# Sums over edge sources in the sheaf layer of a four-layer graph network: f32 one-hot products against bf16 one-hot rows of 784 with three-piece messages

### Which function is being tuned?

```python
xs, xd = x[src], x[dst]
def reflection(a, b):
    h = relu(concatenate([a, b], axis=1) @ W1.T + b1)       # 32 -> 64
    return h @ W2.T + b2                                    # 64 -> 16
def householder(v):
    vn = v / maximum(norm(v), 1e-12)
    return eye(d) - 2.0 * vn[:, :, None] * vn[:, None, :]
F_s, F_d = householder(reflection(xs, xd)), householder(reflection(xd, xs))
L_sd = -einsum('eki,ekj->eij', F_s, F_d)
deg = zeros(n).at[src].add(1).at[dst].add(1)
coef = 1 / sqrt(maximum(deg, 1e-5))[src] * 1 / sqrt(maximum(deg, 1e-5))[dst]
msg_s = coef[:, None] * einsum('eij,ej->ei', L_sd, xd)
msg_d = coef[:, None] * einsum('eji,ej->ei', L_sd, xs)
out = relu(x - zeros_like(x).at[src].add(msg_s) - zeros_like(x).at[dst].add(msg_d))
```

### What was edited?

The source number is split at 3 bits instead of 7: 8 low values times 16 features make the 128 columns of the weights (`wide`, now bf16, in three pieces whose sum is the f32 message), and a one-hot of the 784 high values (`hot_hi`, bf16) is what streams, in two halves of 392. Per edge column there are six bf16 products in place of two f32 ones. VectorE makes the three `wide` pieces of a half block (13 columns) at once, and one one-hot row of 784 for each column; ScalarE spreads the low digits. The scans of all features run as one, over transposed copies that ScalarE makes, with a zero between the features. A pair of columns is padded to 64 elements each, so that one transpose turns both, and the hidden layer of each reads its own 36 rows (at 0 and at 64) as its own product. The index copy moves from a DMA to GpSimd. After the last block the sums are turned and go through DRAM to come back node by node.

```diff
+NLO = P // D
+NHI = NP // NLO
...
-        NW = 4
+        NR = 4
+        PAIR = 64
+        HH = NHI // 2
...
-            got = [sbl(f"got{b}", [P, J, 2, T2]) for b in range(2)]
-            gT = [sbl(f"gT{q}", [P, 2 * P]) for q in range(2)]
+            begunT = [sbl(f"begunT{b}", [P, T2, J + 1]) for b in range(2)]
+            heldT = [sbl(f"heldT{b}", [P, T2, J + 1]) for b in range(2)]
+            got = [sbl(f"got{b}", [P, J, PAIR]) for b in range(2)]
+            gT = [sbl(f"gT{q}", [P, P]) for q in range(2)]
...
-            hot_lo = [sbl(f"hot_lo{q}", [P, JH, P]) for q in range(2)]
-            hot_hi = [sbl(f"hot_hi{q}", [P, JH, C]) for q in range(2)]
-            wide = [sbl(f"wide{q}", [P, C, D]) for q in range(NW)]
+            bits = sbl("bits", [P, NPIECE, JH, D], BF16)
+            lows = [sb(f"sheaf_lows{q}", [P, JH, P], BF16, banks) for q in range(2)]
+            hot_lo = sb("sheaf_hot_lo", [P, JH, P], BF16, banks)
+            wide = [[sb(f"sheaf_wide{b}{q}", [P, NPIECE, JH, P], BF16, banks) for q in range(2)] for b in range(2)]
+            hot_hi = [sb(f"sheaf_hot_hi{q}", [P, NHI], BF16, banks) for q in range(NR)]
...
                 @block.gpsimd
-                            turn_wait(e, s_idx[b], i * 16 + 16)
+                        if at.k >= 2:
+                            turn_wait(e, s_msg, at.of(1, -1))
+                        e.tensor_copy(idx[at.b][:, :], srci[:, at.cols()]).then_inc(s_idx, 1)
...
                     def turned(at, g):
-                        for j in range(2):
-                            mm = e.transpose(pg[q][0:2 * T2, j * P:(j + 1) * P],
-                                             got[at.b][:, 2 * g + j, :, :].rearrange("p t f -> p (t f)"), ident[:, :])
+                        e.transpose(pg[q][:, 0:P], got[at.b][:, 2 * g:2 * g + 2, :].rearrange("p t f -> p (t f)"),
+                                    ident[:, :]).then_inc(s_gT, 1)
                     def hidden(at, g):
-                        e.matmul(pz[q][:, 0:2 * P], Wz[:, :], gT[q][:, :], start=True, stop=True).then_inc(s_z, 1)
+                        for t in range(2):
+                            rows = slice(t * PAIR, t * PAIR + 2 * T2)
+                            e.matmul(pz[:, t * 512:t * 512 + P], Wz[rows, :], gT[q][rows, :],
+                                     start=True, stop=True).then_inc(s_z[t], 1)
...
                     def add(at, j):
-                        for k, (lo, hi) in enumerate(halves):
-                            mm = e.matmul(pacc[k][:, 0:(hi - lo) * D], hot_lo[half][:, col, :],
-                                          wide[(at.b * J + j) % NW][:, lo:hi, :].rearrange("p c f -> p (c f)"),
-                                          start=False, stop=False, skip_group_check=True)
+                        for part in range(NPIECE):
+                            for k in range(2):
+                                mm = e.matmul(pacc[k][:, 0:HH], wide[at.b][half][:, part, col, :],
+                                              hot_hi[(at.b * J + j) % NR][:, k * HH:(k + 1) * HH],
+                                              start=False, stop=False, skip_group_check=True)
...
                 @block.scalar
                     def low_digits(at, half):
-                            e.activation(hot_lo[half][:, j, :], iota_f[:, :], ACT.Square, scale=-1.0,
-                                         bias=src_lo[:, bass.ds(at.of(J, half * JH + j), 1)]).then_inc(s_sq, 1)
-                            e.activation(hot_lo[half][:, :, :], hot_lo[half][:, :, :], ACT.Relu, scale=-1.0,
-                                         bias=ones[:, 0:1]).then_inc(s_lo, 1)
+                        e.copy(lows[half][:, :, :],
+                               src_lo[:, bass.ds(at.of(J, half * JH), JH)][:, :, None].to_broadcast([P, JH, P])).then_inc(s_lows, 1)
+                    def begins(at):
+                        e.copy(same_h[:, :, 1:], same[:, None, at.cols()].to_broadcast([P, T2, J])).then_inc(s_begT_part, 1)
+                        e.copy(begunT[at.b][:, :, 1:], begun[at.b].rearrange("p j f -> p f j")).then_inc(s_begT, 1)
+                    def held(at):
+                        e.copy(got[at.b][:, :, T2:2 * T2], heldT[at.b][:, :, 1:].rearrange("p f j -> p j f")).then_inc(s_held, 1)
...
                 @block.vector
                     def hold(at):
-                        for f in range(T2):
-                            ch.do(e.tensor_tensor_scan(got[at.b][:, :, 1, f], same[:, at.cols()], begun[at.b][:, :, f],
-                                                       got[1 - at.b][:, J - 1, 1, f:f + 1], ALU.mult, ALU.add))
+                        ch.do(e.tensor_tensor_scan(rows(heldT[at.b]), rows(same_h), rows(begunT[at.b]), 0.0, ALU.mult, ALU.add))
-                    def widen(at, j):
+                    def choose(at, j):
                         e.wait_ge(s_acc, at.of(J, j + 1))
-                        e.tensor_tensor(wide[(at.b * J + j) % NW][:, :, :],
-                                        msg[at.b][:, j, 1, :][:, None, :].to_broadcast([P, C, D]),
-                                        hot_hi[half][:, col, :][:, :, None].to_broadcast([P, C, D]),
-                                        ALU.mult).then_inc(s_wide, 1)
+                        e.tensor_scalar(hot_hi[(at.b * J + j) % NR][:, :], number[:, :], src_hi[:, bass.ds(at.of(J, j), 1)], None,
+                                        ALU.is_equal).then_inc(s_hot, 1)
...
+                    def widened(at, half):
+                        def hot():
+                            return e.tensor_tensor(hot_lo[:, :, :], lows[half][:, :, :],
+                                                   low[:, None, :].to_broadcast([P, JH, P]), ALU.is_equal)
+                        def copied(part):
+                            return lambda: e.tensor_copy(bits[:, part, :, :], sent[:, :, :])
+                        def left(part):
+                            return lambda: e.tensor_tensor(out, sent[:, :, :], bits[:, part, :, :], ALU.subtract)
+                        def spread(part):
+                            return lambda: e.tensor_tensor(
+                                wide[at.b][half][:, part, :, :].rearrange("p j (t f) -> p j t f", t=NLO),
+                                bits[:, part, :, None, :].to_broadcast([P, JH, NLO, D]),
+                                hot_lo.rearrange("p j (t f) -> p j t f", t=NLO), ALU.mult)
+                        return [[copied(0), hot], [left(0)], [copied(1)], [left(1)], [spread(0), spread(1), spread(2)]]
```

More of the change, by code:

```diff
@@ L1314, in gnn_kernel @@
             banks = ExitStack()
[L1315 to L1322, removed]
+            part_i = sb("sheaf_part_i", [P, L], I32, banks)
+            lows = [sb(f"sheaf_lows{q}", [P, JH, P], BF16, banks) for q in range(2)]
+            hot_lo = sb("sheaf_hot_lo", [P, JH, P], BF16, banks)
+            wide = [[sb(f"sheaf_wide{b}{q}", [P, NPIECE, JH, P], BF16, banks) for q in range(2)] for b in range(2)]
+            hot_hi = [sb(f"sheaf_hot_hi{q}", [P, NHI], BF16, banks) for q in range(NR)]
+            turn = sb("sheaf_turn", [P, NHI], F32, banks)
+            back = sb("sheaf_back", [NHI // 7, 7, P], F32, banks)
+            pg, pv, pacc = ([ps(f"sheaf_{n}{q}", [P, 512], banks) for q in range(2)] for n in ("g", "v", "acc"))
+            pz = ps("sheaf_z", [P, 1024], banks)
+            s_v, s_w, s_one, s_pool, s_parts, s_gT, s_gTc, s_zc, s_used, s_vc, s_vfree, s_hot, s_acc, s_wide, s_lows = seml(
+                "v", "w", "one", "pool", "parts", "gT", "gTc", "zc", "used", "vc", "vfree", "hot", "acc", "wide", "lows")
+            s_lo, s_msg, s_idx, s_held, s_scan, s_begT, s_begT_part, s_run, s_same, s_out = seml(
+                "lo", "msg", "idx", "held", "scan", "begT", "begT_part", "run", "same", "out")
+            s_z = seml("z_even", "z_odd")
+            s_begun, s_got_l, s_got_r, s_st, s_kept = (seml(f"{n}0", f"{n}1") for n in ("begun", "got_l", "got_r", "st", "kept"))
+            s_got = (s_got_l, s_got_r)
             start_rows = starts.rearrange("(p l) f -> p l f", p=P)
@@ L1332, in _ @@
                     w1, w2 = a["L2_W1T"], a["L2_W2T"]
[L1333 to L1343, removed]
+                    for r0 in (0, PAIR):
+                        s, d, one = slice(r0, r0 + D), slice(r0 + T2, r0 + T2 + D), slice(r0 + D + 1, r0 + D + 2)
+                        for t, n in ((Wz[s, 0:H2], w1[0:D, :]), (Wz[d, 0:H2], w1[D:2 * D, :]),
+                                     (Wz[d, H2:], w1[0:D, :]), (Wz[s, H2:], w1[D:2 * D, :]),
+                                     (Wz[one, 0:H2], a["L2_gnn_b1"]), (Wz[one, H2:], a["L2_gnn_b1"])):
+                            e.dma_start(t, n).then_inc(s_w, 16)
+                    e.dma_start(W2[0:H2, 0:D], w2).then_inc(s_w, 16)
+                    e.dma_start(W2[H2:, D:], w2).then_inc(s_w, 16)
+                    e.dma_start(b2.rearrange("k (n f) -> k n f", f=D),
```

(134 more changed lines are left out.)

148 lines of the change are left out of this document (77 added, 71 removed).

### Where does the old version spend its time?

How to read it: one execution, slowest core, us unless ns; L and a number is a source line. 1 busy time by engine, 2 the same in 40 slices (tenths; PEclk the granted TensorE clock), 3 DMA queues, 4 the chain that set the end, 5 groups by cost and what they waited for, 6 DMA issues and landing times. The chain is left out here.

```text
span 13885.7 us, 145702 instructions
## 1 busy us (share of the span) xinstructions
PE 9406.1 (68%) x37314; PEld 4843.1 (35%) x37314; DVE 8836.8 (64%) x15229; ACT 2911.2 (21%) x6475; POOL 7085.1 (51%) x6564
## 2 busy tenths in 40 slices
PE   2666674777777729888888888825665655556553
PEld 2333332333333315555555555512222222222221
DVE  9444443555555527677677777737777777777778
ACT  0343441111111103333333333301111111111110
POOL 0445453444444444444444444447676676676663
PEclk9877785777776759999999999967777777777776
DMA  1111110111111110000000000011111111111112
GB/s 58 41 39 39 39 40 17 26 26 28 26 26 27 28 13 12 11 12 11 11 12 11 12 12 12 10 18 48 52 54 54 49 54 54 52 55 51 54 51 92
DMA packets 365989, 463.92 MB, mean 33 GB/s; under 512 B 176597, under 2 KB 307164, under 8 KB 350941
## 3 DMA queue, kind: packets, MB, share of 16 engines
q1 hardware_dynamic: 168285, 342.29, 7.1%
q0 software_dynamic: 197504, 119.78, 4.9%
HBM read 226.49 MB, written 235.13 MB: 33 GB/s over the span
## 5 line engine op out<-in xcount | busy, mean ns | idle before, releaser
L1380 POOL DMA_INDIRECT sheaf_got<-tab,sheaf_idx x1612 | 1835.3, 1139 | 2059.7 <-DMA sheaf_idx<-in_src 1587.1
L1949 PE MATMUL attn_q<-attn_T,ident 128*128 128x512 f32 x3520 | 1881.5, 684 | 1401.7 <-DVE attn_T L2093 1401.7
L1445 PE MATMUL sheaf_acc<-sheaf_wide,sheaf_hot_lo 128*128 128x400 f32 (+1 forms) x6448 | 2539.4, 530 | 210.0 <-issue 130.1
L1908 POOL DMA_INDIRECT attn_got<-tab,attn_idx x1760 | 2009.9, 1142 | 608.3 <-issue 505.9
L1564 DVE TENSOR_TENSOR sheaf_wide<-sheaf_msg,sheaf_hot_hi 128x784 f32<-128x784 f32 x1612 | 1558.1, 967 | 788.3 <-PE sheaf_acc L1445 548.4
L2015 DVE TENSOR_TENSOR attn_T<-attn_w,attn_got 128x1024 f32<-128x1024 f32 x880 | 1056.5, 1221 | 1083.9 <-remote 689.7
L1949 PEld LDWEIGHTS attn_q<-attn_T,ident 128*128 128x128 f32 x3520 | 731.4, 219 | 2473.2 <-issue 2473.2
L1445 PEld LDWEIGHTS sheaf_acc<-sheaf_wide,sheaf_hot_lo 128*128 128x128 f32 x6448 | 1201.4, 201 | 980.6 <-issue 431.1
L1021 POOL DMA_INDIRECT nnconv_got<-tab,nnconv_idx x1116 | 1067.1, 956 | 370.0 <-issue 322.0
L1984 ACT ACTIVATE attn_T<-attn_T 128x2048 f32<-128x2048 f32 x220 | 420.2, 1910 | 3757.5 <-DVEq L83 3698.3
L769 PE MATMUL gcn_acc<-gcn_hot,pieces 128*128 128x512 bf16 x3906 | 971.9, 405 | 74.6 <-issue 70.8
(11 more groups left out here) (401 smaller groups left out, 13401.6 us busy)
## 6 DMA issues: line engine op xcount, KB each, us to landing
states<-attn_S SPq DMA_DIRECT2D x110, 1536.0 KB, 5.1
attn_got<-tab,attn_idx POOLq DMA_INDIRECT x1760
sheaf_got<-tab,sheaf_idx POOLq DMA_INDIRECT x1612
gcn_key<-src_key SPq DMA_DIRECT2D x62, 384.0 KB
gcn_blk<-src_blk SPq DMA_DIRECT2D x62, 384.0 KB
nnconv_got<-tab,nnconv_idx POOLq DMA_INDIRECT x1116
nnconv_key<-src_key SPq DMA_DIRECT2D x62, 256.0 KB
nnconv_blk<-src_blk SPq DMA_DIRECT2D x62, 256.0 KB
```

Source lines behind the costliest of these rows:

```text
L1380: e.indirect_dma_start(out=got[b][:, j, 0, :], out_offset=None, in_=tab[2], in_offset=indices(idx[b], j)).then_inc(s_got[int(j >= JA)][b], 16)
L1445: mm = e.matmul(pacc[k][:, 0:(hi - lo) * D], hot_lo[half][:, col, :], wide[(at.b * J + j) % NW][:, lo:hi, :].rearrange("p c f -> p (c f)") ...
L1908: e.indirect_dma_start(out=got[at.b][:, j, :], out_offset=None, in_=tab[3], in_offset=indices(idx[at.b], j)).then_inc(s_got[at.b], 16)
L1949: mm = e.matmul(pq[q % 2][:, :], ident[:, :], T[at.b][:, q, n, :], start=n == 0, stop=n == 3)
```

### How long did it take before?

| | |
|---|---|
| time, median of 3 | 13864.33 us |
| the profiled execution: time / span | 13887.41 us / 13885.7 us |
| granted TensorE clock, mean over the span | 0.792 |
| PE busy, whole span | 9406.1 us (68%) |
| DVE busy, whole span | 8836.8 us (64%) |
| POOL busy, whole span | 7085.1 us (51%) |
| ACT busy, whole span | 2911.2 us (21%) |
| first and last sum over sources (`sheaf_acc`) | 5237.4 and 9112.4 us |
| scans of `hold`, 18 a block, 128x26 f32 | 260 ns each |
| scans of `scan_block` in the sheaf stage, 16 a block, 128x26 f32 | 258 ns each |
| low digits on ACT, 128x128 f32, 26 a block | 392 ns each |
| high digits on DVE, 128x637 f32, 2 a block | 824 ns each |

### Did it help?

Change in run time: +1.5%.

The kernel after the change takes 14075.54 us (median of 10 runs, 13996.26 to 14155.51) against 13857.86 us (median of 10) of the kernel before: the ratio is 1.0147, with a 95% interval of 1.0111 to 1.0183. It is slower by 1.5%, where 4.4% faster was forecast. The profiled execution took 14145.46 us, its span is 14143.6 us, the granted TensorE clock 0.757 over the span (0.792 before).

The account below looks back on a forecast made before the run. TensorE was taken to bound the sheaf layer, with VectorE behind it; afterwards three engines near 40 us give 52 us a block. 10.3 x 62 = 640 us less, some 25 us more, gives 13250 us, range 12880 to 13600.

Parts of the forecast that it names:

- TensorE's work per block falls from 55 to 42 us: Sheaf layer, TensorE: 156 bf16 products of 392 columns at 191 ns, 30 us, replace 41 us of sums; 2 us more off.
- VectorE needs 36 to 43 us instead of 44: Sheaf layer, VectorE: 25 us of wide products leave; 13 us of comparisons and about 14 us or half that come in.
- 4 to 5 were put down: Sheaf layer, VectorE: one scan in place of 18 or 16 saves 4 to 5 us a block.
- GpSimd's 26 gathers are a floor of 37.5 us, and nothing more: Sheaf layer, GpSimd: 26 gathers of 1139 ns plus 0.3 us between them set a floor of 37.5 us a block.
- Three engines near 40 us, coupled through short buffers, give 52 us a block and not 42: Sheaf layer: TensorE, VectorE and GpSimd stand near 40 us, so coupling makes a block 52 us, not 42.
- The 62.5 us from which the forecast subtracts: Sheaf layer before the change: 62 blocks from 5237 to 9112 us, 62.5 us a block.
- 10.3 were forecast: Sheaf layer: saving of 10.3 us a block over 62 blocks, 640 us less.
- The strongest way to slower: Sheaf layer: TensorE, with more gaps, falls to 1.2 GHz; some 74 us a block, kernel 14600 us; slower by over 1%: 0.07.
- 25 us for preparation and the way back: Outside the blocks: longer preparation and the way back through DRAM add some 25 us.

### Why was the prediction wrong?

It forecast 13250 us; the kernel takes 14075.54 us. The main cause: **while GpSimd issues its 26 gathers of a block back to back, semaphore increments of TensorE's matmuls arrive up to 20 us late, TensorE, VectorE and ScalarE come to a stand, and the new form loses far more by it than the old one.** (Late means: after the modelled end of the matmul.) With 2 of 26 gathers kept, no increment was over 0.34 us late, and the changed kernel took 12700.78 us against 13283.88 us of the old one treated in the same way (0.956). With all gathers kept but spread over the block, the changed kernel took 13181.66 us, 0.9426 (0.9386 to 0.9465) of the kernel before as it stands, and its worst increment was 6.1 us late. The old kernel with its gathers spread in the same way took 13551.14 us, 0.9684 (0.964 to 0.9729), so that the change by itself is worth 2.7% there (0.973, between 0.965 and 0.982).

- *TensorE's work per block falls from 55 to 42 us.* Right. With 2 of 26 gathers TensorE is busy 92.5% of 45.1 us, 41.7 us. With all of them it is 45 to 46 us (busy 677 and 699 us in two stretches of 1000 us, at 66.4 us a block), since part of the work runs at the lower clock.
- *VectorE needs 36 to 43 us instead of 44.* Right, at the low end: it is busy 527 and 546 us in the same two stretches, 35 to 36 us of a block. The one-hot row takes 426 ns, the product of 1664 bf16 elements about 1 us, and the scan of 486 elements 1171 ns in place of 18 of 260 ns; both scans (the other 1058 ns in place of 16 of 258) save 6.6 us a block where 4 to 5 were put down.
- *GpSimd's 26 gathers are a floor of 37.5 us, and nothing more.* This is the step that failed. As a floor it held (34 us now). But the sum took the gathers as work beside the others and put what they cost the others at nothing, when they slow them down: the old kernel summed 0.383 columns a us while they ran and 0.439 between them, the new one 0.268 and 0.500. The trace of before had the sign of it: VectorE idle 135 us in 2000 for a semaphore whose writer the profile doesn't see at that moment ("remote"), in waits up to 7.5 us long, and ScalarE 264 us before its copies of turned rows, up to 11.5 us long.
- *Three engines near 40 us, coupled through short buffers, give 52 us a block and not 42.* As the kernel stands a block takes 66.4 us. It is 51.3 us with the gathers spread, but that agreement is in part luck: there increments are still up to 6.1 us late, and with 2 of 26 gathers, so hardly any delay, a block takes 45.1 us. The coupling alone is thus worth some 3 us over TensorE's 42, not 10; the rest of the 10 is what the gathers cost. The 62.5 us from which the forecast subtracts hold such a cost too (53.4 us with 2 gathers), so the saving by like against like is 8.3 us a block without and 6.4 us with spread gathers, where 10.3 were forecast. (62.5 less 52 is 10.5; the 10 us of time that this makes don't matter here.)
- *The strongest way to slower: the clock falls to 1.2 GHz and a block takes 74 us.* The granted clock did fall, from 0.93 to 0.80, but behind the stops: in one block read in detail TensorE stood still for 4.9 us, and its products took twice the time after it (six in 2.15 us, twelve in 2.16 before); with 2 of 26 gathers it is granted 0.97. It adds to the loss: TensorE's work of 45 to 46 us a block in place of 41.7 is some 200 to 290 us over the stage, an estimate, of the 1320 us that lie between 66.4 and 45.1 us a block. The kernel became slower, as this side said, but mainly by the late increments, which the prediction doesn't have, and not by 74 us of work on TensorE.
- *25 us for preparation and the way back.* 17 us by the two profiles, which is less than two executions of one kernel differ by, so its size isn't resolved.

Why the new form is hit harder is shown in part. Undoing the column pairs in halves alone (one 256-column product for the hidden layer with one increment and two PSUM tiles in turn, in place of two products with an increment each and one tile) gave 13893.47 us, 182 us less, and brought the kernel level with before (1.0008, 0.9933 to 1.0083). In halves, each pair of columns waits for ScalarE's relu of the pair before it, a round trip through a TensorE increment; that this round trip, and not the 13 further increments a block, makes the 182 us is argued and not tested by itself. The rest, that bf16 sums and single scans together won nothing on balance with gathers back to back, goes with the lateness, but which of the two brings the longer backlog (1% of the increments are over 17 us late, 7 us before) stays open. The number of increments is not a likely reason: 52 more a block in the old kernel, on a semaphore that nobody waits for, gave 1.0029 (0.9941 to 1.0118).

### What carries over to other kernels?

When a kernel gathers with indirect DMAs from GpSimd, cut the trace at the gathers and compare the pace of the other engines inside and outside: here that gap (0.268 against 0.500 columns a us) outweighed everything that the operations themselves had saved. If waits put down to "remote" sit behind TensorE, hold the gathers apart (here one wait for each, on the progress of the block) before making the other engines faster; it gave the new form 7% and the old one 3%. Where a change adds a round trip per unit, count its buffers against the longest delay of a semaphore in the trace, not the mean: undoing the column pairs in halves, which took such a round trip out among other things, gave 182 us here.

### What did the runs show of the hardware that was not expected?

- A matmul's increment is seen 0.01 to 0.05 us after its modelled end when GpSimd is quiet, and up to 19.9 us late while it issues gathers; increments held back then arrive together behind the last gather (seven between 7057.41 and 7057.70 us, the last gather ended at 7053.8). Over 35 rows of gathers in the new kernel the last late one came 3.0 to 4.1 us after the end of the last gather, in the old one 0.7 to 3.0 us. The recorded increments of VectorE and ScalarE were not late. By which path the gathers hold TensorE's up isn't shown, nor whether it is the increment or the matmul's last write that is held, as the ends of matmuls are modelled; the matmuls behind it went on at their pace (twelve products in 2.16 us). The Trainium skill, page SBUF — State Buffer, section Who interferes with whom, says that TensorE and ScalarE never wait on anyone for SBUF ports; the trace doesn't contradict it, as the bf16 products of the first 12 us of a row of gathers have the same median, 329 ns, as all those of the kernel with 2 gathers a block.
- The lateness builds up: in the first 15 us after the start of a row of gathers the new kernel still summed 1.4 columns in 3 us, between 24 and 36 us only 0.1 in 3 us (a row lasts 34 us), and with the gathers held apart by waits (292 waits in 2000 us, 1.8 us each on average) the worst increment was 6.1 us late.
- One scan of 128x486 f32 takes 1171 ns, 2.4 ns an element, and one of 128x26 takes 260 ns: 2.0 ns for each element more.
